# A feed-forward turned and multiplied four tiles behind, and a state space in four like parts with its gate product on GpSimd

## Chip, cores and metric

One Trainium2 chip, all 8 of its cores, one program on each. Every core computes the first three of the four layers' parts for all 4096 tokens and then the last attention and the experts for its own 512 tokens. No core waits for another in the stages treated here. The metric is the device time in microseconds (us) of the slowest core.

## Reference

Four parts, each on a layer-normalized input and added to x (4096 tokens, 256 features, float32). What is computed in the two parts that matter:

```python
# feed-forward: blocks of 16 values are rounded to FP4 (E2M1) with a scale of their own
gate = fp4_linear(x, w_gate)            # 256 -> 704
y = fp4_linear(x, w_up)                 # 256 -> 704
h = jax.nn.silu(gate) * y
return fp4_linear(h, w_down)            # 704 -> 256, both sides quantized

# state space
xi, z = jnp.split(x @ W_in, 2, axis=-1)                 # 256 -> 2 x 512
proj = xi @ W_xp                                        # 512 -> 1 + 64 + 64
delta = jax.nn.softplus(proj[..., :1])
B, C = proj[..., 1:65] @ W_B, proj[..., 65:] @ W_C      # 64 -> 512 each
h = scan(exp(delta * A), B * xi)                        # h_t = a_t h_(t-1) + b_t
y = (C * h + D * xi) * jax.nn.silu(z)
return y @ W_out                                        # 512 -> 256
```

Ahead of them stands a linear attention with a second-order feature map, behind them a softmax attention and a mixture of experts. They are not changed.

## The kernel before

Stages follow each other: the linear attention, `ffn`, `state_space`, keys and values, softmax attention, output and experts. Every engine runs its own list of instructions, written out by hand, and waits on semaphores (`wait_ge`) whose counts say how many steps of another engine are done. A float32 product is made of three matmuls of rounded halves (`multiply`, L102 to L104: high by high, rest by high, high by rest); so each operand needs a copy by ScalarE (the high half) and a difference by VectorE or GpSimd (the rest).

**Feed-forward** (`ffn`, 32 tiles of 128 tokens). A *joint job* j quantizes, in one set of buffers, the normalized input of tile j (256 columns) and the products silu(gate) × up of tile j − AHEAD (704 columns): 960 columns in most jobs, 256 in the first ones, 704 in the last. Its steps: maximum of a block, scale, inverse (VectorE, L1022 to L1033), normalize (GpSimd, L1037), two ScalarE steps that make the unit of rounding (`units`, L1041 and L1043), round up (VectorE, L1048), round down and dequantize (GpSimd, L1053 and L1057). There are three sets of buffers (`SETS`) and two output tiles `quant_out`; the dequantizing of job j waits until job j − 2's output has been turned. GpSimd's order is normalize j, then round down and dequantize j − 1. TensorE's round i: `turn_product(i)` (six transposes, L1307), `gate_up(i + MULTIPLIED)` (24 matmuls of 352 columns), `turn_input(i + AHEAD)` (L1282), `down(i)`. Both turns read the output of job i + AHEAD. VectorE makes the product of a tile (`products`, L1152) as soon as its `gate_up` is done. Before, `AHEAD, MULTIPLIED = 4, 3` (L1065). From the seventh or eighth job on GpSimd splits, after every third job, a piece of the state space's weights (L1372), seven in all.

**State space** (`state_space`, 8 blocks b of 512 tokens; the 512 inner features in 4 parts m of 128). PSUM: `ps_m` has four banks, bank m holds in turn the projection xi(m), the gate projection z(m), and, for m = 2 and 3, the inputs of the next block's parameters; `ps_p` holds B and C of one part; `ps_t` the turned inputs or the outputs. Per part m VectorE does `state_input` (B × xi), `scan`, `state_output` (C × h), `skip` (+ D × xi) and `gate` (× silu(z), L1684). `parameters(b, m)` on TensorE (L1504) overwrites `ps_p` and waits for the part's `state_output` before it. ScalarE copies xi out of PSUM, makes silu(z) (L1625), the softplus and the decay `ab` (Exp, Ln and Exp, each with a table load of its own, and one for Silu), the high halves of the outputs (L1590) and of the turned inputs. GpSimd normalizes the inputs two blocks ahead (`norm`, L1417, one buffer `xn`) and makes the rests of the outputs (L1745). TensorE's order of one block was

```python
parameters(b, 0)
inputs_of_parameters(b + 1)
parameters(b, 1)
project_xi(b + 1, 0..2)
parameters(b, 2); output(b - 1, (0, 1))
parameters(b, 3); project_xi(b + 1, 3); output(b - 1, (2, 3))
project_gate(b + 1, 0..1); turn(b + 2); project_gate(b + 1, 2..3)
```

`project_xi(b, 2)` waits for `bc_rest`, `project_xi(b, 3)` for `lin_ready`, since these read the banks; `inputs_of_parameters(b + 1)` waits until ScalarE has read z(3) and z(2) of block b out of their banks.

## Time and profile before

| what | us |
|---|---|
| median of 3 runs | 1782.51 |
| lowest, highest | 1779.34, 1921.36 |
| the profiled execution | 1781.02 |
| its span, slowest core | 1779.3 |
| the other cores' spans | 1769.4 to 1778.7 |

The profiled execution's time is that of the whole launch on the slowest core; its span runs from the first to the last instruction in the profile. All times inside the trace count from the span's start. PE is TensorE (its entries overlap, since matmuls are pipelined), PEld its weight loads, DVE VectorE, ACT ScalarE, POOL GpSimd. In lines of the timeline the brackets at the end tell how long the engine had been idle and what released it.

### The profile page before, as it was taken

Reading aid. Unit: us, or ns where it says so; the run is one execution under the profiler, and the core shown is the slowest. Engines: PE = TensorE matmul, PEld = TensorE weight load, DVE = VectorE, ACT = ScalarE, POOL = GpSimd, SP = SyncE. Lnnn points to the kernel's source line nnn. Section 1 sums busy time; section 2 is a strip of 40 time slices with the busy share of each in tenths; the row PEclk is TensorE's granted clock in tenths of the full one; section 3 lists DMA queues with packets and bytes.
Section 4 is the critical chain, followed back from the end, with each engine's and each line's share of the span. In section 5 each row is a group of like instructions: output and inputs, shape, how many; then the busy total and the mean of one; then the engine's idle time right before and its main releaser. Section 6 shows DMA issues by size and latency. Waiting matters only on the chain. (4 is left out here: it accounts for less than half of the span.)

```text
span 1779.3 us, 54434 instructions; the slowest of 8 cores (1769.4 to 1779.3 us)
## 1 busy us (share of the span) xinstructions
PE 1616.7 (91%) x23846; PEld 1187.8 (67%) x23846; DVE 1364.7 (77%) x2296; ACT 944.8 (53%) x1441; POOL 357.5 (20%) x266
## 2 busy tenths in 40 slices
PE   6999999999999999789999789997687999999977
PEld 4777778777777777678889767676672444444433
DVE  5888778787777777567777558888577999999727
ACT  5444444444444444366555365643561778777851
POOL 1000000000000000178887515533200000000000
PEclk9999999999999999799999899998895999999989
DMA  5000000000000000300000000000145333333000
GB/s 159 3 3 15 15 14 15 15 13 15 15 12 3 4 3 4 102 1 1 1 1 1 22 0 1 1 1 1 45 171 90 52 58 58 58 58 61 2 1 12
DMA packets 33755, 49.28 MB, mean 28 GB/s; under 512 B 6968, under 2 KB 25152, under 8 KB 32064
## 3 DMA queue, kind: packets, MB, share of 16 engines
q1 hardware_dynamic: 33520, 45.80, 11.3%
q8 instruction: 190, 3.11, 0.7%
q14 instruction: 45, 0.37, 0.1%
HBM read 32.21 MB, written 12.32 MB: 25 GB/s over the span
## 5 line engine op out<-in xcount | busy, mean ns | idle before, releaser
L2165 DVE TENSOR_REDUCE soft_pm<-soft_ring 128x1 f32<-128x1024 f32 x256 | 310.4, 1222 | 31.2 <-PE soft_ring L2229 25.1
L2151 ACT ACTIVATE x_X<-soft_ring 128x1024 f32<-128x1024 f32 x256 | 262.1, 1025 | 100.8 <-PE soft_ring L2239 98.0
L562 ACT ACTIVATE tay_qaT<-tay_ring 128x512 f32<-128x512 f32 x128 | 69.6, 596 | 209.6 <-PE tay_ring L654 209.5
L2266 PE MATMUL soft_acc<-x_X,x_V 128*32 128x256 f32 x2048 | 164.7, 394 | 1.7 <-ACT x_X L2151 0.8
L572 ACT ACTIVATE tay_pk<-tay_sc 128x1024 f32<-128x1024 f32 x64 | 65.7, 1027 | 88.3 <-PE tay_ob L111 88.0
L2239 PE MATMUL soft_ring<-soft_q,soft_k 50*128 50x512 f32 x384 | 95.9, 496 | 0.0
L2229 PE MATMUL soft_ring<-soft_k,soft_q 48*128 48x512 f32 x384 | 89.2, 463 | 1.9 <-DVE soft_pm L2165 1.9
L2266 PEld LDWEIGHTS soft_acc<-x_X,x_V 128*32 128x32 f32 x2048 | 40.5, 108 | 67.8 <-issue 60.4
L798 POOL TENSOR_TENSOR tay_piece<-tay_piece,tay_inv 128x256 f32<-128x256 f32 (+1 forms) x18 | 11.0, 612 | 367.4 <-DVE tay_inv L794 367.4
L111 PE MATMUL tay_jn<-tay_vt,tay_ka 128*32 128x65 f32 x3968 | 76.8, 222 | 2.1 <-DVE tay_S L459 2.0
L111 PE MATMUL tay_ob<-tay_S,tay_qaT 128*32 128x65 f32 x3968 | 72.0, 220 | 7.2 <-issue 7.0
L426 DVE SCALAR_TENSOR_TENSOR tay_pk<-tay_pk,tay_mask 128x1024 f32<-128x1024 f32 x64 | 77.5, 1211 | 0.0
L102 PE MATMUL tay_ring<-tay_wo_high,tay_yT_high 128*128 128x256 f32 x256 | 76.0, 297 | 1.5 <-DVE tay_yT_rest L382 1.5
L2417 POOL MEMSET moe_before<- 128x64 f32 x1 | 0.2, 152 | 382.6 <-POOLq L2299 382.6
L1745 POOL TENSOR_TENSOR ssm_yT_rest<-ssm_y,ssm_yT_high 128x512 fp32r<-128x512 f32 x30 | 51.3, 1742 | 126.7 <-ACT ssm_yT_high L1590 126.7
L2239 PEld LDWEIGHTS soft_ring<-soft_q,soft_k 50*128 50x128 f32 x384 | 35.7, 183 | 61.3 <-issue 37.5
L111 PEld LDWEIGHTS tay_jn<-tay_vt,tay_ka 128*32 128x32 f32 x3968 | 61.5, 109 | 22.6 <-issue 18.6
L1152 DVE TENSOR_TENSOR ffn_src<-ffn_sg,ffn_u 128x704 f32<-128x704 f32 x32 | 28.4, 887 | 60.9 <-PE ffn_u L104 60.9
L111 PE MATMUL tay_ob<-tay_vt,tay_pk 128*32 128x65 f32 x4096 | 72.4, 221 | 1.6 <-issue 1.6
L1053 POOL TENSOR_TENSOR ffn_v<-ffn_v,ffn_e 128x960 f32<-128x960 f32 (+2 forms) x36 | 73.2, 2035 | 0.0
L103 PE MATMUL tay_ring<-tay_wo_rest,tay_yT_high 128*128 128x256 f32 x256 | 72.6, 284 | 0.0
L104 PE MATMUL tay_ring<-tay_wo_high,tay_yT_rest 128*128 128x256 f32 x256 | 72.4, 283 | 0.0
(427 smaller groups left out, 4775.3 us busy)
## 6 DMA issues: line engine op xcount, KB each, us to landing
soft_k<-k SPq DMA_DIRECT2D x72, 128.0 KB, 4.0
k<-x_parts SPq DMA_DIRECT2D x16, 512.0 KB, 4.3
x_X<-in_x SPq DMA_DIRECT2D x3, 1024.0 KB, 17.2
quantized<-tay_piece SPq DMA_DIRECT2D x18, 128.0 KB, 1.7
ffn_quant<-quantized SPq DMA_DIRECT2D x6, 384.0 KB, 7.0
soft_q<-q SPq DMA_DIRECT2D x72, 32.0 KB, 3.7
x_k<-k SPq DMA_DIRECT2D x18, 128.0 KB, 3.8
x_we<-in_We SPq DMA_DIRECT2D x8, 256.0 KB
```

The costliest lines, as they stand in the source:

```text
L102: pe.matmul(out, a_high, b_high, start=start, stop=False)
L103: pe.matmul(out, a_high, b_rest, start=False, stop=False)
L104: return pe.matmul(out, a_rest, b_high, start=False, stop=stop)
L111: last = pe.matmul(out[c:c + Q], lhsT[:, c:c + Q], rhs, start=start, stop=stop, skip_group_check=True)
L426: dve.scalar_tensor_tensor(p, p, 1.0, mask[:, :].unsqueeze(1).to_broadcast([P, HALF, P]), ALU.add, ALU.mult).then_inc(masked, 1)
L562: act.activation(own[:, :, r * PAIR:r * PAIR + PAIR, :], ring[:, BANK["a", n, part], :].rearrange("p (j c t) -> p j c t", j=2, t=P), ACT.S ...
L1053: self.done(pool.tensor_tensor(self.flat(self.w.v), self.flat(self.w.v), self.flat(self.w.e), ALU.subtract))
L2151: act.activation(pk[:, t % 2, 2 * half:2 * half + 2, :], ring[:, SLOT["sc", t, half], :, :], ACT.Exp).then_inc(exp_done, 1)
L2165: dve.tensor_reduce(pm[h % 2][:, qt, kb:kb + 1], ring[:, SLOT["max", h, qt, kb], :, :], axis=AX.XY, op=ALU.max).then_inc(max_done, 1)
L2229: last = pe.matmul(to[:, r, :], qst[i][rows, qt * P:qt * P + P], kst[i][rows, kb * BLK:kb * BLK + BLK], start=True, stop=True)
L2239: last = pe.matmul(to[:, r, :], kst[h % SLOTS][rows, key:key + P], qst[h % SLOTS][rows, :], start=True, stop=True)
L2266: last = pe.matmul(acc[h % 2][CG * j:CG * j + CG, QUERIES[part]], g.V[:, tile, h, :], pk[:, t % 2, j, QUERIES[part]], start=s == 0 and par ...
```

## The change

In the feed-forward two constants grow by one. In the state space all of a block's projections are moved between its own parameter steps: gates 1 to 3 of block b are projected after `parameters(b, 0)` instead of in block b − 1; `turn(b + 2)` goes between them; the inputs of the parameters and the projections of xi of the next block follow. ScalarE's list is put together anew (`front`, `gate`; the high halves of the outputs in two pairs, the first pair of block b ahead of the decay of block b + 1, the second behind the first Silu of block b + 1). VectorE loses the gate product; its adds and statistics of a block come in two halves, after parts 2 and 3. GpSimd gets the gate product, its `norm` goes one block further ahead (`b + 3`), and it makes rests pair by pair; at the end it makes two rests behind the last gate product, and VectorE the other two as before. Waits that count blocks move along (`x_done`, `x_rest`).

```diff
@@ ffn
-    AHEAD, MULTIPLIED = 4, 3
+    AHEAD, MULTIPLIED = 5, 4
@@ state_space, tensor: turn(b)
-                    if b >= 3:
-                        pe.wait_ge(x_done, (b - 2) * 2)
+                    if b >= 4:
+                        pe.wait_ge(x_done, (b - 3) * 2)
@@ output(b, tiles)
-                    pe.wait_ge(x_rest, min(b + 3, NB))
+                    pe.wait_ge(x_rest, min(b + 4, NB))
@@ order of TensorE
                 project_xi(0, 2)
+                project_gate(0, 0)
                 project_xi(0, 3)
-                project_gate(0, 0)
-                project_gate(0, 1)
                 turn(1)
-                project_gate(0, 2)
-                project_gate(0, 3)
                 for b in range(NB):
                     more = b < NB - 1
                     parameters(b, 0)
+                    project_gate(b, 1)
+                    project_gate(b, 2)
+                    if b + 2 < NB:
+                        turn(b + 2)
+                    project_gate(b, 3)
+                    parameters(b, 1)
                     if more:
                         inputs_of_parameters(b + 1)
-                    parameters(b, 1)
-                    if more:
-                        for m in range(3):
-                            project_xi(b + 1, m)
+                        project_xi(b + 1, 0)
+                        project_xi(b + 1, 1)
                     parameters(b, 2)
                     if b >= 1:
                         output(b - 1, (0, 1))
+                    if more:
+                        project_xi(b + 1, 2)
                     parameters(b, 3)
-                    if more:
-                        project_xi(b + 1, 3)
                     if b >= 1:
                         output(b - 1, (2, 3))
                     if more:
                         project_gate(b + 1, 0)
-                        project_gate(b + 1, 1)
-                        if b + 2 < NB:
-                            turn(b + 2)
-                        project_gate(b + 1, 2)
-                        project_gate(b + 1, 3)
+                        project_xi(b + 1, 3)
@@ scalar
+                def front(b):
+                    act.wait_ge(d_ready, b * 2 + 1)
+                    act.activation(dl[0][:, :], ps_m[:, 3, :], ACT.Abs).then_inc(softplus, 1)
...
+                    for m in range(3):
+                        copy_xi(b, m)
+                    if b > 0:
+                        high_of_outputs(b - 1, 0)
+                    act.wait_ge(lin_ready, b + 1)
+                    if b >= 2:
+                        act.wait_ge(h_ready, (b - 1) * NI)
+                    act.activation(ab[b % 2][:, :], dl[0][:, :], ACT.Exp, scale=na[:, 0:1]).then_inc(ab_ready, 1)
+                    copy_xi(b, 3)
...
+                front(0)
+                turned_inputs(1)
                 for b in range(NB):
                     if b >= 2:
                         act.wait_ge(y_ready, (b - 1) * NI)
+                    gate(b, 0)
                     if b > 0:
-                        high_of_outputs(b - 1)
-                high_of_outputs(NB - 1)
+                        high_of_outputs(b - 1, NI // 2)
+                    for m in range(1, NI):
+                        gate(b, m)
+                    if b + 2 < NB:
+                        turned_inputs(b + 2)
+                    if b + 1 < NB:
+                        front(b + 1)
+                for m0 in (0, NI // 2):
+                    high_of_outputs(NB - 1, m0)
@@ vector
                     for m in range(NI):
                         state_input(b, m)
                         scan(b, m)
-                        if m == 1 and more:
+                        if b == 0 and m == 0:
+                            rest_of_inputs(1)
+                        if m == 1 and b + 2 < NB:
+                            rest_of_inputs(b + 2)
+                        if m == 2 and more:
                             rest_of_bc(b + 1)
+                        if m == 3 and more:
+                            step(b + 1)
                         state_output(b, m)
-                        if m == 3 and b > 0:
-                            add(b - 1, 1)
                         skip(b, m)
-                        gate(b, m)
-                        if m == 1 and more:
-                            step(b + 1)
-                        if m == 2 and b > 0:
-                            add(b - 1, 0)
-                    if b > 0:
-                        statistics(b - 1)
-                    if b + 2 < NB:
-                        rest_of_inputs(b + 2)
+                        if m >= 2 and b > 0:
+                            add(b - 1, m - 2)
+                            statistics(b - 1, m - 2)
@@ gpsimd
                 norm(pool, 1)
+                norm(pool, 2)
                 for b in range(NB):
-                    if b + 2 < NB:
-                        norm(pool, b + 2)
-                    rest_of_outputs(b)
+                    if b > 0:
+                        rest_of_outputs(b - 1, 2)
+                        rest_of_outputs(b - 1, 3)
+                    gate(b, 0)
+                    if b + 3 < NB:
+                        norm(pool, b + 3)
+                    gate(b, 1)
+                    gate(b, 2)
+                    if b < NB - 1:
+                        rest_of_outputs(b, 0)
+                        rest_of_outputs(b, 1)
+                    gate(b, 3)
+                for m in range(NI // 2):
+                    rest_of_outputs(NB - 1, m)
```

## Rows read from the trace of the kernel before

**Rows 1.** Busy time by stretch; columns: stretch, length, then busy us (instructions), clock, DMA.

```profile
729.60:774.98 45.38, 31.55 (x149) 27.72 (x150) 26.02 (x71) 25.54 (x55) 18.75 (x19) 0.74 0.35 99
...
774.98:991.12 216.14, 202.58 (x1403) 192.94 (x1402) 164.49 (x308) 125.57 (x228) 178.19 (x93) 1.00 0.00 1
...
991.12:1012.50 21.38, 14.01 (x90) 12.40 (x89) 10.49 (x23) 4.80 (x13) 9.08 (x6) 0.84 0.00 0
...
1012.50:1038.71 26.21, 21.77 (x102) 17.86 (x102) 8.54 (x24) 17.17 (x24) 7.48 (x7) 0.87 0.14 36
...
1062.65:1226.34 163.69, 150.59 (x834) 116.60 (x833) 137.44 (x173) 92.35 (x131) 72.25 (x44) 1.00 0.00 1
```

**Rows 2.** VectorE's gate product in order of time; start, duration, instruction, idle before.

```profile
876.14 0.89 DVE L1152 TENSOR_TENSOR ffn_src<-ffn_sg,ffn_u 128x704 f32<-128x704 f32 x1 [1.74 <-PE ffn_u L104]
...
883.68 0.89 DVE L1152 TENSOR_TENSOR ffn_src<-ffn_sg,ffn_u 128x704 f32<-128x704 f32 x1 [1.69 <-PE ffn_u L104]
...
891.86 0.89 DVE L1152 TENSOR_TENSOR ffn_src<-ffn_sg,ffn_u 128x704 f32<-128x704 f32 x1 [1.68 <-PE ffn_u L104]
...
983.94 0.89 DVE L1152 TENSOR_TENSOR ffn_src<-ffn_sg,ffn_u 128x704 f32<-128x704 f32 x1 [1.91 <-PE ffn_u L104]
...
991.12 0.89 DVE L1152 TENSOR_TENSOR ffn_src<-ffn_sg,ffn_u 128x704 f32<-128x704 f32 x1 [1.87 <-PE ffn_u L104]
```

**Rows 3.** TensorE's turns in order of time, feed-forward, steady part and end.

```profile
875.88 0.38 PE L1282 MATMUL ffn_t<-all_ident,ffn_quant_out 128*128 128x128 f32 x2
...
878.87 0.87 PE L1307 MATMUL ffn_h<-all_ident,ffn_quant_out 128*128 128x128 f32 x6 [0.29 <-POOL ffn_quant_out L1057]
...
986.31 0.87 PE L1307 MATMUL ffn_h<-all_ident,ffn_quant_out 128*128 128x128 f32 x6
...
999.72 1.54 PE L1307 MATMUL ffn_h<-all_ident,ffn_quant_out 128*128 128x128 f32 x6 [5.58 <-POOL ffn_quant_out L1057]
```

**Rows 4.** Groups of GpSimd's instructions, 774.98 to 991.12: count, busy us, mean ns, idle.

```profile
L1053 POOL TENSOR_TENSOR ffn_v<-ffn_v,ffn_e 128x960 f32<-128x960 f32 x27 | 61.3, 2270 | 0.0
...
L1057 POOL TENSOR_TENSOR ffn_quant_out<-ffn_v,ffn_scale 128x960 f32<-128x960 f32 x27 | 49.3, 1827 | 4.8 <-POOL ffn_v L1053 4.7
...
L1037 POOL TENSOR_TENSOR ffn_v<-ffn_src,ffn_inv 128x960 f32<-128x960 f32 x25 | 45.8, 1832 | 27.6 <-DVE ffn_inv L1033 27.6
...
L1372 POOL TENSOR_TENSOR w_w_in_rest<-w_raw_in,w_w_in_high 128x512 fp32r<-128x512 f32 x4 | 8.8, 2211 | 0.0
```

**Rows 5.** GpSimd in order of time, one dequantizing step.

```profile
876.98 1.83 POOL L1057 TENSOR_TENSOR ffn_quant_out<-ffn_v,ffn_scale 128x960 f32<-128x960 f32 x1 [0.17 <-POOL ffn_v L1053]
```

**Rows 6.** Groups of VectorE's instructions, 1062.65 to 1226.34 (six blocks).

```profile
L1665 DVE TENSOR_TENSOR_SCAN ssm_hs<-ssm_ab,ssm_hs,ssm_bx 128x512 f32<-128x512 f32 x24 | 37.1, 1545 | 1.4
L1684 DVE TENSOR_TENSOR ssm_y<-ssm_y,ssm_sz 128x512 f32<-128x512 f32 x24 | 22.4, 935 | 0.8
...
L1655 DVE TENSOR_TENSOR ssm_bx<-ssm_p,ssm_xi 128x512 f32<-128x512 f32 x24 | 16.4, 684 | 8.3 <-PE ssm_p L1504 8.3
```

**Rows 7.** The tiles' views, whole stage: duration ns min/median/max, first and last start.

```profile
L1665 DVE TENSOR_TENSOR_SCAN ssm_hs<-ssm_ab,ssm_hs,ssm_bx x32: 1282/1474/1854, 1040.5 to 1243.6; 128x512 f32<-128x512 f32 x32
...
L1745 POOL TENSOR_TENSOR ssm_yT_rest<-ssm_y,ssm_yT_high x30: 1272/1740/2203, 1064.0 to 1248.4; 128x512 fp32r<-128x512 f32 x30
```

**Rows 8.** Waits of 1062.65 to 1226.34: us in total, times, longest us.

```profile
PE ssm_m L102 <- DVE ssm_bc_rest L1644: 8.8, 6, 1.5
...
PE ssm_p L1504 <- DVE ssm_bx L1670: 3.7, 6, 0.6
```

**Rows 9.** TensorE in order of time, start of the state space.

```profile
1034.95 1.04 PE L1442 MATMUL ssm_t<-all_ident,ssm_xn 128*128 128x128 f32 x8
```

**Rows 10.** Groups of GpSimd's instructions, the same six blocks.

```profile
L1417 POOL TENSOR_SCALAR ssm_xn<-x_X,all_mean,all_rstd 128x256 f32<-128x256 f32 x20 | 31.2, 1571 | 0.0
```

**Rows 11.** Groups of ScalarE's instructions, the same six blocks.

```profile
L1590 ACT ACTIVATE ssm_yT_high<-ssm_y 128x512 fp32r<-128x512 f32 x24 | 13.1, 623 | 0.0
...
L1603 ACT ACT_TABLE_LOAD x6 | 7.7, 1283 | 0.1
```

More of the change, by code:

```diff
@@ L1582, in copy_xi, with high_of_outputs, gate @@
                     act.activation(xi[b % 2][:, m, :], ps_m[:, m, :], ACT.Copy).then_inc(xi_read, 1)
[L1584 removed]
+                def high_of_outputs(b, m0):
                     if b > 0:
                         act.wait_ge(o_ready, b * TPB)
[L1588 removed]
+                    for m in range(m0, m0 + 2):
                         act.wait_ge(y_ready, b * NI + m + 1)
                         act.activation(yT.high[:, m, :], y[:, m, :], ACT.Copy).then_inc(y_high, 1)
[L1592 to L1598 removed]
+                def gate(b, m):
+                    act.wait_ge(z_made, b * NI + m + 1)
+                    act.activation(sz[b % 2][:, m, :], ps_m[:, m, :], ACT.Silu).then_inc(z_read, 1)
+                def front(b):
                     act.wait_ge(d_ready, b * 2 + 1)
@@ L1690, in add, with statistics @@
                     dve.tensor_tensor(x, x, out, ALU.add).then_inc(x_done, 1)
-                def statistics(b):
-                    for j in range(TPB):
-                        dve.wait_ge(x_done, b * 2 + j // 2 + 1)
+                def statistics(b, bank):
+                    for j in range(2 * bank, 2 * bank + 2):
+                        dve.wait_ge(x_done, b * 2 + bank + 1)
                         dve.bn_stats(g.six[:, b * TPB + j, :], g.X[:, b * TPB + j, :])
@@ L1707, in _ @@
                 step(0)
-                rest_of_inputs(1)
                 for b in range(NB):
@@ L1741, in _, with rest_of_outputs, gate @@
             def _(pool):
-                def rest_of_outputs(b):
-                    for m in range(NI if b < NB - 1 else NI // 2):
-                        pool.wait_ge(y_high, b * NI + m + 1)
-                        pool.tensor_tensor(yT.rest[:, m, :], y[:, m, :], yT.high[:, m, :].bitcast(F32), ALU.subtract
-                                           ).then_inc(y_rest, 1)
+                def rest_of_outputs(b, m):
+                    pool.wait_ge(y_high, b * NI + m + 1)
+                    pool.tensor_tensor(yT.rest[:, m, :], y[:, m, :], yT.high[:, m, :].bitcast(F32), ALU.subtract
+                                       ).then_inc(y_rest, 1)
+                def gate(b, m):
+                    pool.wait_ge(skip_ready, b * NI + m + 1)
+                    pool.wait_ge(z_read, b * NI + m + 1)
+                    pool.tensor_tensor(y[:, m, :], y[:, m, :], sz[b % 2][:, m, :], ALU.mult).then_inc(y_ready, 1)
                 norm(pool, 1)
+                norm(pool, 2)
                 for b in range(NB):
-                    if b + 2 < NB:
-                        norm(pool, b + 2)
-                    rest_of_outputs(b)
+                    if b > 0:
[12 more added lines that the diff above has]
+                    rest_of_outputs(NB - 1, m)
 def load_projections(nc, g, a, st):
```

28 lines of the change are left out of this document (7 added, 21 removed).

## The prediction

> **What bounds the kernel now.** The span is 1779.3 us. A pipelined TensorE can look busy and still be waiting, so I cut the span at the stages that the change touches and first read busy time stretch by stretch [rows 1], then the instructions in order of time, then the waits. The feed-forward takes 282.9 us (729.6 to 1012.5), its 28 steady tiles 216.14 of them; of the state space, blocks 1 to 6 take 163.69 (27.28 each), behind a start of 26.21 and a first block of 23.94. Nothing else is edited, and each core does both stages for all tokens, so what they save comes off the end.
>
> Feed-forward: I followed the gate product that VectorE makes once per tile [rows 2]. Its distance is mostly 7.54 us, 8.18 us in seven tiles (883.68 to 891.86), and 7.18 us at the end. TensorE's first work of a round, the turn of the quantized products, waits 0.29 us for GpSimd's last step at 878.87 and for nothing at 986.31, where the distance is 7.18 [rows 3]. So with no wait TensorE needs 7.18 us per tile, and the rest of 216.14 − 28 × 7.18 = 15.1 us is a loop: product n, maximum, inverse, three GpSimd steps, turn n, then input products n+3. It closes over three tiles, because MULTIPLIED is 3.
>
> State space: per block TensorE waits for VectorE's bc_rest (8.8 us in six blocks) and for its state output (3.7 us) [rows 8]. VectorE is busy 137.44 of 163.69 us [rows 1], 22.9 per block, so the two engines hand the wait to each other.
>
> **The change, feed-forward.** With 4 instead of 3, the same loop closes over four tiles. Its length is 3 × 7.54 = 22.6 us, so it would allow 5.7 us per tile. What is late next is TensorE at 7.18. GpSimd's steps on a tile are 2.27 + 1.83 + 1.83 us, with 0.2 of gaps 6.1; in seven tiles a split of state space weights of 2.21 follows ([rows 4]; three groups of it, one shown), so over three tiles it needs (3 × 6.1 + 2.2) / 3 = 6.8, under 7.18. It falls up to 1.1 us behind in a split tile; the path through ScalarE's unit and input copy has about that much room, so I charge 1 us in all (0 to 4). Quantized output still has two buffers: GpSimd's step j now waits for the input turn of j−2, which ends 0.12 us after the product of a round begins (875.88 + 0.38 against 876.14 [rows 2, 3]), while that step starts at 876.98 [rows 5], 0.84 after it and, with rounds of 7.18 instead of 7.6, some 1.3 after it: over 1 us of cover. If that were gone, the next normalizing would be queued behind that wait, and the product's whole chain behind it.
> - Steady tiles: −15.1 + 1.
> - Start: one more input-only job before tile 0. VectorE has four instructions of 26.02/71 = 0.37 us, ScalarE three of 25.54/55 = 0.46 [rows 1]: +1.4. In return the first products come back from GpSimd under the fourth tile's multiplications; I take 1.0 of it back (an estimate; −2 to +2 for the pair).
> - Tail: TensorE idles 5.58 us before the turn at 999.72 [rows 3] at the end of the pipeline. One more tile's turn and down product (7.18 less some 4.0 of gate/up, 3.2 us) moves into that hole. The last job's latency stays, so only the order of the last three down products shortens: 21.38 [rows 1] to about 19.7, −1.7 (−3 to 0). The 3.2 us are in the 28 periods already.
>
> Sum −15.4, bounds −19 to −6.
>
> **The change, state space.** *VectorE loses the gate product*: 24 of mean 0.935 us in six blocks, 3.7 per block [rows 6]; that leaves 22.9 − 3.7 = 19.2 us. *GpSimd gains it*. No row shows this product there; the nearest, of the same shape and two SBUF inputs, runs 1.27 us at least, 1.74 in the median, 2.20 at most [rows 7]. I take 1.74, since VectorE is nearly always busy beside it. GpSimd then has 8 × 1.74 + 4 × 1.57 [rows 10] = 20.2 us per block, under TensorE's need. Below 1.27 there is no row, so a gain from it is excluded.
>
> *What VectorE pays*: a scan takes 1.28 us at least, with GpSimd idle, and 1.85 beside its products [rows 7]; the mean is 1.545 [rows 6]. With GpSimd busy most of the block all four go to 1.85: +1.2. VectorE: 20.4 (19.2 to 24), still cover.
>
> *TensorE* has the same instructions in another order. Minus its waits a block is 27.28 − 12.5/6 = 25.2 us. A projection (six matmuls of 512 columns) takes 1.4 us (worked out under Start), so by columns inputs_of_parameters takes 2.8 and half an output (24 of 256) 2.9 with its changeover; parameters take 0.9 to 1.1, what is left. With the gates of the block spread between parameters 0 and 1, 4.2 + 0.8 us of work covers input, scan and output on VectorE (0.68 [rows 6] + 1.85 + as much again as the input = 3.2 and handover). Between parameters 1 and 2 lie inputs_of_parameters and two projections, 5.7. Between 2 and 3: the first output half (2.9 us) ahead of project_xi 2, which waits for bc_rest, queued behind input and scan: 0.9 + 0.7 + 1.85 + 0.7 = 4.1 from the start of parameters 2, against 0.9 + 2.9 = 3.8. A wait of 0.3 us is left of today's 1.5. Last, bank 3: inputs_of_parameters(b+1) needs ScalarE's Silu of m=3, projected just ahead of parameters 1. That Silu stands behind two high copies (0.62 each [rows 11]) which wait for GpSimd's gate product of m=3, itself behind two rests; these start only when the second output half is done. With 1.74 us each the chain ends 0.1 to 0.3 us ahead of need; I charge 0.2. The four table loads of 1.28 us per block [rows 11] stay four, and none stands in that chain later than today's. So per block +0.5 of new waits: −12.5 + 3.0 = −9.5 for six blocks (−13 to +3).
>
> *Start*: turn(1) at 1034.95 and parameters 0 at 1038.71 [rows 1, 9] are 3.76 us apart, two projections and the turn of 0.9, so 1.4 us a projection. Three of them now follow parameters 0: −4.2, and −0.3 for waits met earlier. Block 0, from its parameters 0 on: two gates to 3.7; turn(2) waits until GpSimd, released by turn(1), has normalized block 2, to 5.2; gate 3 and parameters 1 to 7.5; inputs_of_parameters and two projections (5.7) to 13.2; parameters 2 to 14.1; with no output half here project_xi 2 waits for bc_rest until 16.9, 2.8 us; it and parameters 3 take until 19.2; step is done at 22.0 and project_xi 3 at 23.4. That is about the 23.94 of today (1038.71 to 1062.65 [rows 1]): −0.4. *Tail*: the last gate product and two rests run on GpSimd one behind another where VectorE and GpSimd shared them: −0.5 (−3 to +3).
>
> Sum −4.5 − 0.4 − 9.5 − 0.5 = −14.9, bounds −21 to +3.
>
> Together −30.3. The profiled execution took 1781.02 us (1779.3 of span, 1.7 around it): 1750.7. The median of the runs is 1.5 above it: **1752 us**.
>
> **A rule that speaks against it.** Scans and the skip have two SBUF inputs and now meet GpSimd nearly all the time. The rows show 0.57 us added to a scan beside a stream of products, less than half a GpSimd product. The Trainium skill (SBUF — State Buffer, "Who interferes with whom") says that such a pair shares a read port under an exclusive lock: the later one blocks for the whole instruction. By that rule the result is rival 2. The mean of the scans in the trace speaks against a full block each time.
>
> **Rivals.**
> 1. *Better*: no wait at all in either stage. −17.5 in the first, 12.5 + 4.9 + 1 in the second: 1782.5 − 36 = 1747 or a little less. For it: the waits that I charge are guesses of tenths. Against: the two paths just named meet within 0.3 us. 0.15.
> 2. *VectorE blocked behind GpSimd in full*: four scans and four skips each 1.27 us later: 19.2 + 8 × 1.27 = 29.4 us, minus what they already hold (4 × 0.27), 28.3 per block. VectorE bounds, 1.0 us worse than before: 1782.5 − 15.4 − 4.5 + 7 = 1770. For: scans at 1.85. Against: the row mean. With half of it, 1760. 0.15.
> 3. *Feed-forward meets the two output buffers or late GpSimd* and stays at 7.5: 1782.5 − 2 − 14.9 = 1766. For: only 1.3 us of cover and GpSimd at 95%. Against: 7.18 already seen late in the stage. 0.12.
> 4. *Slower*: the chain second output half, two rests and the gate product on GpSimd, high copies, Silu, bank 3. It holds three GpSimd products; 2 us each is where it meets TensorE, and above that each us costs 3 per block. At 3.6 us a product, seven blocks give back 20 us and the kernel is no faster; at 4 us, 7 × (25.5 + 5.9 − 27.3) − 19.9 = +9: 1791. For: nothing above 2.20 in the rows. 0.03.
>
> That the steps stay in effect unchanged is excluded: both edits alter what a wait counts.
>
> **Numbers.** Forecast 0.55, rivals 0.15, 0.15, 0.12, 0.03. The range 1742 to 1770 takes in rivals 1 to 3. A difference of 2% (35.7 us, about what a measurement of this kernel tells from no change) lies at 1746.9: faster 0.18, within 0.80, slower 0.02.
>
> **What would show it.** Right: gate products in the feed-forward 7.2 us apart with no wait at the turn; first parameters of blocks 25.5 to 26 apart; VectorE idle 4 us per block; start of the state space 4.5 shorter. Wrong: turn waits left; scans over 2 us; TensorE waiting for Silu by more than 0.5 us per block; GpSimd's gate product over 2.2 us.

## The result, and the profile after

The changed kernel took 1758.93 us (median of 4 runs, 1758.36 to 1762.94), 0.9873 of the kernel before (95% interval 0.9852 to 0.9893): 22.6 us less where 30.3 were forecast, and under the 2% that the forecast took as the bound of a clear change. Its profiled execution took 1757.0 us of span on the slowest core. Runs disturbed on one die are left out of every ratio here.

Stage lengths tell more than the ratios. The table has, from each trace, the median over the eight cores; a stage runs from its first instruction on VectorE to that of the next, and "steady" is the time from the fourth gate product (L1152) to the last.

| us | feed-forward | start | steady | tail | state space |
|---|---|---|---|---|---|
| before | 283.5 | 45.85 | 216.0 | 21.6 | 248.95 |
| after | 279.5 | 43.4 | 215.9 | 19.75 | 230.8 |

Of the two stages' 22.2 us, 18.15 are the state space's. The feed-forward's steady part, for which I had forecast −14.1, gave nothing. The busy time by stretch on core 1, the slowest; start, steady part and tail of the feed-forward, then start and blocks 1 to 6 of the state space, against [rows 1]:

```profile
733.05:776.45 43.40, 29.39 (x143) 25.69 (x144) 26.00 (x71) 24.05 (x53) 18.74 (x21) 0.76 0.35 104
776.45:992.31 215.86, 206.92 (x1385) 191.03 (x1383) 185.94 (x307) 126.67 (x228) 178.36 (x94) 1.00 0.00 1
992.31:1012.51 20.20, 16.17 (x114) 14.43 (x113) 12.41 (x28) 5.74 (x16) 9.06 (x6) 0.92 0.00 1
1012.51:1033.83 21.32, 17.20 (x82) 14.18 (x83) 7.34 (x23) 13.38 (x19) 4.84 (x4) 0.84 0.17 44
1060.21:1208.62 148.41, 148.41 (x835) 115.41 (x834) 113.06 (x149) 91.97 (x131) 84.87 (x64) 1.00 0.00 1
```

In the last line TensorE is busy for all of the six blocks; its waits [rows 8] are gone, and a block takes 24.73 us. In the second line VectorE (third pair) is busy 185.9 us where it had been busy 164.5, with as many instructions (307 and 308) in the same length. That is the clue. The groups of VectorE and GpSimd in the steady part, first the round-up and GpSimd's normalizing before (core 0), then the changed kernel (core 1). The entry "(+1 forms)" says that jobs of 256 or 704 columns are counted too:

```profile
L1048 DVE SCALAR_TENSOR_TENSOR ffn_v<-ffn_v,ffn_e 128x960 f32<-128x960 f32 (+1 forms) x28 | 38.6, 1377 | 0.0
L1037 POOL TENSOR_TENSOR ffn_v<-ffn_src,ffn_inv 128x960 f32<-128x960 f32 (+1 forms) x28 | 50.0, 1785 | 32.8 <-DVE ffn_inv L1033 32.8
```

```profile
L1048 DVE SCALAR_TENSOR_TENSOR ffn_v<-ffn_v,ffn_e 128x960 f32<-128x960 f32 (+1 forms) x28 | 60.9, 2175 | 0.0
...
L1152 DVE TENSOR_TENSOR ffn_src<-ffn_sg,ffn_u 128x704 f32<-128x704 f32 x29 | 25.3, 873 | 6.3 <-PE ffn_u L104 5.2 <-issue 1.1
...
L1182 DVE TENSOR_TENSOR ffn_xqT_rest<-ffn_t,ffn_xqT_high 128x256 fp32r<-128x256 f32 x28 | 11.9, 424 | 21.8 <-ACT ffn_xqT_high L1232 21.8
...
L1037 POOL TENSOR_TENSOR ffn_v<-ffn_src,ffn_inv 128x960 f32<-128x960 f32 (+1 forms) x29 | 51.3, 1767 | 33.4 <-DVE ffn_inv L1033 33.4
```

The depth did what it should at one point: the gate product waits 5.2 us in all for its matmuls, where it had waited 1.7 to 1.9 us in each tile [rows 2]. But the round-up L1048 has a mean of 2.18 us where it had 1.38, which makes up the 21 us that VectorE is busier (60.9 against 38.6 in all), and GpSimd still idles for the inverse, 33.4 us (32.8 before; the 27.6 of [rows 4] are those of the jobs of 960 columns alone). One tile of the changed kernel in order of time, VectorE, then GpSimd:

```profile
872.75 0.42 DVE L1182 TENSOR_TENSOR ffn_xqT_rest<-ffn_t,ffn_xqT_high 128x256 fp32r<-128x256 f32 x1 [0.62 <-ACT ffn_xqT_high L1232]
...
873.21 2.31 DVE L1048 SCALAR_TENSOR_TENSOR ffn_v<-ffn_v,ffn_e 128x960 f32<-128x960 f32 x1
875.44 0.51 DVE L1033 RECIPROCAL ffn_inv<-ffn_scale 128x60 f32<-128x60 f32 x1
...
872.67 1.83 POOL L1057 TENSOR_TENSOR ffn_quant_out<-ffn_v,ffn_scale 128x960 f32<-128x960 f32 x1 [0.17 <-POOL ffn_v L1053]
876.03 1.83 POOL L1037 TENSOR_TENSOR ffn_v<-ffn_src,ffn_inv 128x960 f32<-128x960 f32 x1 [1.53 <-DVE ffn_inv L1033]
...
882.04 2.22 POOL L1372 TENSOR_TENSOR w_w_params_rest<-w_raw_params,w_w_params_high 128x512 fp32r<-128x512 f32 x1
```

The round-up starts 0.54 us after the dequantizing L1057 and ends 1.02 us after it; the inverse (0.51) stands behind the round-up on VectorE, and GpSimd's next normalizing waits for it, 1.53 us. So a tile is GpSimd's three steps with their gaps, 6.06 us, and 1.53 of idle: the measured 7.58. A splitting (L1372) fills the gap and is itself 2.22 us long. Two theories had to be told apart. *Lock* (theory A in the expectations for the feed-forward): VectorE's round-up and GpSimd's instruction exclude each other, so the later of the two waits, and its wait is counted in its duration. I call such an instruction held. *Copy* (theory B): nothing excludes anything, and all depends on how late ScalarE's input copy (L1232) comes.

In the state space, the groups of blocks 1 to 6, against [rows 6, 7, 10]:

```profile
L1745 POOL TENSOR_TENSOR ssm_yT_rest<-ssm_y,ssm_yT_high 128x512 fp32r<-128x512 f32 x24 | 34.2, 1447 | 31.5 <-ACT ssm_yT_high L1587 31.5
L1674 DVE TENSOR_TENSOR_SCAN ssm_hs<-ssm_ab,ssm_hs,ssm_bx 128x512 f32<-128x512 f32 x24 | 31.8, 1325 | 1.4
L1751 POOL TENSOR_TENSOR ssm_y<-ssm_y,ssm_sz 128x512 f32<-128x512 f32 x24 | 30.9, 1289 | 33.0 <-DVE ssm_y L1687 33.0
...
L1417 POOL TENSOR_SCALAR ssm_xn<-x_X,all_mean,all_rstd 128x256 f32<-128x256 f32 x16 | 21.3, 1340 | 0.0
```

The product takes 1.29 us on GpSimd (I had taken 1.74), and scans became shorter, 1.325 in the mean where it was 1.545 (I had taken 1.85). Block 0 got longer; TensorE's waits there on core 1:

```profile
PE ssm_m L102 <- DVE ssm_bc_rest L1653: 2.8, 1, 2.8
PE ssm_m L102 <- DVE w_raw_params L1658: 1.6, 1, 1.6
```

### The profile page after: what moved, and what is told of

The parts are those of the page before. It is cut to its first block and busy times, and to the rows that moved or that the text cites. A ratio compares the mean times of both kernels' runs of the same rounds, so it can differ in the third digit from the quotient of the medians.

```text
span 1757.0 us, 54452 instructions; the slowest of 8 cores (1746.4 to 1757.0 us)
## 1 busy us (share of the span) xinstructions
PE 1614.9 (92%) x23846; PEld 1180.8 (67%) x23846; DVE 1358.1 (77%) x2268; ACT 945.3 (54%) x1443; POOL 386.7 (22%) x301
## 5 line engine op out<-in xcount | busy, mean ns | idle before, releaser
L111 PE MATMUL tay_ob<-tay_SB,tay_qbT 128*32 128x260 f32 x992 | 70.5, 383 | 4.1 <-issue 3.9
L1053 POOL TENSOR_TENSOR ffn_v<-ffn_v,ffn_e 128x960 f32<-128x960 f32 (+2 forms) x37 | 73.1, 1976 | 0.0
L1037 POOL TENSOR_TENSOR ffn_v<-ffn_src,ffn_inv 128x960 f32<-128x960 f32 (+2 forms) x37 | 59.4, 1605 | 53.0 <-DVE ffn_inv L1033 53.0
```

The source lines that it names most:

```text
L111: last = pe.matmul(out[c:c + Q], lhsT[:, c:c + Q], rhs, start=start, stop=stop, skip_group_check=True)
L1053: self.done(pool.tensor_tensor(self.flat(self.w.v), self.flat(self.w.v), self.flat(self.w.e), ALU.subtract))
```

## The experiments

The same measures for each kernel; ratio to the kernel before on the same chip, with its interval. The changed kernel's two ratios differ by 0.0014 and most intervals are wider than that, so a stage length decides where it can.

| kernel | ratio | feed-forward | start | steady | tail | state space |
|---|---|---|---|---|---|---|
| after | 0.9873 [0.9852, 0.9893] | 279.5 | 43.4 | 215.9 | 19.75 | 230.8 |
| e18_after_again | 0.9887 [0.9858, 0.9916] | 279.85 | 43.45 | 215.9 | 20.4 | 229.6 |
| e1_ffn_only | 0.9998 [0.9975, 1.002] | 281.35 | 44.95 | 215.95 | 20.45 | 248.5 |
| e2_ssm_only | 0.99 [0.9877, 0.9922] | 282.8 | 45.45 | 216.1 | 21.35 | 231.0 |
| e3_inverse_first | 0.9826 [0.9797, 0.9854] | 268.75 | 43.65 | 205.9 | 19.15 | 230.85 |
| e4_copy_first | 0.9832 [0.9733, 0.9932] | 264.9 | 40.7 | 204.0 | 20.45 | 230.75 |
| e17_copy_again | 0.9803 [0.978, 0.9825] | 264.5 | 40.25 | 204.0 | 20.45 | 230.6 |
| e9_inverse_and_copy | 0.9813 [0.9797, 0.9828] | 268.25 | 39.95 | 207.9 | 20.5 | 230.8 |
| e10_copy_filler | 0.9804 [0.975, 0.9857] | 273.55 | 42.0 | 211.2 | 20.6 | 230.0 |
| e15_copy_stats | 0.989 [0.9868, 0.9911] | 280.35 | 42.0 | 216.8 | 20.85 | 230.9 |
| e11_copy_shallow | 0.9915 [0.9899, 0.993] | 284.9 | 46.9 | 216.3 | 21.7 | 229.8 |
| e12_copy_split | 0.9806 [0.9749, 0.9862] | 268.9 | 40.3 | 208.0 | 20.6 | 229.75 |
| e5_split_vector | 0.9851 [0.9798, 0.9904] | 278.65 | 43.4 | 214.7 | 20.5 | 230.25 |
| e7_gate_back | 0.989 [0.9837, 0.9942] | 281.1 | 44.3 | 216.0 | 20.5 | 235.5 |
| e14_gate_only | 0.9959 [0.9936, 0.9982] | 282.45 | 45.1 | 216.1 | 21.35 | 238.5 |
| e13_gate_twice | 0.9909 [0.9893, 0.9925] | 279.45 | 43.5 | 215.9 | 19.75 | 232.8 |

**Each half of the change alone.** e1_ffn_only is the kernel before with `AHEAD, MULTIPLIED = 5, 4`; e2_ssm_only is the changed kernel with `4, 3`.

> The kernel before with the two feed-forward constants alone (5 and 4 for 4 and 3). Theory A: the tile's period is set by GpSimd and VectorE, whose round-up (two SBUF inputs) runs only when GpSimd's dequantizing has ended, with inverse and GpSimd's next normalizing queued behind it: 6.06 + 1.5 = 7.57 us, and 8.17 in the seven tiles with a weight split; depth plays no part. Then gate products stay 7.58 and 8.17 us apart, and only the start of the stage gains: 2 to 4 us, about 1779. Theory D (depth is the bound, as I forecast): 7.2 us apart, about 1767.

> The changed kernel with the feed-forward's constants back at 4 and 3: the state space alone. If the parts add up, 3 to 4 us above the changed kernel, 1762, ratio 0.989 to 0.990, and the state space 229 to 231 us as in the changed kernel. If the deeper feed-forward were worth its 15 us somewhere that I don't see, 1774.

The gain is the state space's. The depth alone takes 2 us off the feed-forward's start and tail and nothing off its steady part.

**Round-up and inverse: lock or copy?** e3_inverse_first makes the inverse ahead of the round-up on VectorE, e4_copy_first puts ScalarE's input copy ahead of the unit steps.

```diff
@@ e3, vector
-                    order = scaled, turned, scaled, before, scaled, added, added, out
+                    order = scaled, turned, scaled, scaled, before, added, added, out
@@ e4, scalar
+                    if part >= AHEAD - 1 and 0 < i + AHEAD < NT:
+                        input_copy(i + AHEAD)
                     joint(units, i + AHEAD + MULTIPLIED - 1)
                     if part < AHEAD - 1:
                         weight_highs(act, *share(part))
-                    if 0 < i + AHEAD < NT:
+                    if part < AHEAD - 1 and 0 < i + AHEAD < NT:
                         input_copy(i + AHEAD)
```

> The changed kernel with VectorE's inverse ahead of its round-up. Theory A has two outcomes by who gets in first when the dequantizing ends. Round-up first: normalizing follows at +1.02, period 6.06 + 1.02 = 7.1, TensorE at 7.18 bounds, 21 tiles x 0.4 = 8 us less, 1751. Normalizing first: round-up waits for it too (over 3.5 us long), inverse to normalizing to round-up closes at about 7.75: 4 us more, 1763. Either way GpSimd's wait of 1.53 us before normalizing shrinks and the round-up's length changes. Theory B: no difference.

> The changed kernel with ScalarE's input copy ahead of its two unit steps. Theory B (the copy stands behind the units, so VectorE's rest of inputs waits 0.62 us for it and sends everything late): period 0.6 us shorter, 17 us less, 1742. Theory A: VectorE's wait goes, its round-up starts 0.6 us earlier and lasts 0.6 us longer, ending 1.02 us after the dequantizing as before; period 7.57, no difference (1759, +-2).

Both took 10 to 12 us off the steady part. e3 refutes copy alone, which had it unchanged. e4 refutes the lock as I had put it (VectorE always the one held), which had e4 unchanged; copy had asked 17 us of it. In time order e4 shows why (core 0; round-up and inverse, then dequantizing and normalizing):

```profile
880.22 1.16 DVE L1048 SCALAR_TENSOR_TENSOR ffn_v<-ffn_v,ffn_e 128x960 f32<-128x960 f32 x1 [1.02 <-ACT ffn_e L1043]
881.29 0.52 DVE L1033 RECIPROCAL ffn_inv<-ffn_scale 128x60 f32<-128x60 f32 x1
...
880.40 2.67 POOL L1057 TENSOR_TENSOR ffn_quant_out<-ffn_v,ffn_scale 128x960 f32<-128x960 f32 x1 [0.17 <-POOL ffn_v L1053]
883.03 1.83 POOL L1037 TENSOR_TENSOR ffn_v<-ffn_src,ffn_inv 128x960 f32<-128x960 f32 x1
```

The round-up starts 0.18 us ahead of the dequantizing and takes 1.16; now the dequantizing is the one held, 2.67 instead of 1.83. That costs GpSimd 0.84 where the other order cost it 1.53: 6.85 us a tile. Three tiles with one splitting (1.30, undisturbed) make 3 × 6.85 + 1.30 = 21.85 us; measured are 7.18 + 7.19 + 7.44 = 21.8. In e3 the dequantizing starts first, so the round-up is held. When it gets its turn it holds the normalizing, which the early inverse has already released. In e3's view by tile (min/median/max ns) the normalizing is the long one:

```profile
L1037 POOL TENSOR_TENSOR ffn_v<-ffn_src,ffn_inv x37: 621/2614/2752, 730.5 to 977.4; 128x960 f32<-128x960 f32 x27, 128x256 f32<-128x256 f32 x5, 128x704 f32<-128x704 f32 x5
...
L1048 DVE SCALAR_TENSOR_TENSOR ffn_v<-ffn_v,ffn_e x37: 361/1673/2025, 733.0 to 981.1; 128x960 f32<-128x960 f32 x27, 128x256 f32<-128x256 f32 x5, 128x704 f32<-128x704 f32 x5
```

The refined theory: who starts first runs, and the other is held until it has ended. To test it, e4's round-up was held back by spare work on VectorE ahead of it, in e10_copy_filler a memset, in e15_copy_stats a statistics instruction.

```diff
                 def round_up(j):
-                    job(j, AFTER_UNIT).round_up(dve)
+                    J = job(j, AFTER_UNIT)
+                    J.wait(dve)
+                    dve.memset(idle[:, 0:384], 0.0)
+                    J.round_up(dve)
@@ e15 in place of the memset
+                    dve.bn_stats(idle[:, :], g.X[:, NT - 1, :])
```

> The kernel of e4_copy_first, with work added: each round-up of an input on VectorE has a memset of 384 columns of a spare tile right ahead of it, behind the same waits, which holds the round-up back by some 0.4 us. The copy of the inputs stays ahead on ScalarE, as in e4. Theory A (whichever of VectorE's round-up and GpSimd's instruction starts first runs, the other is held to its end): the round-up starts behind GpSimd's dequantizing again, so it is back near 2.0 to 2.3 us a piece, the inverse behind it comes late, GpSimd idles for it, and the period is again 7.4 to 7.6 us: some 20 us above e4, near 1759. Theory B (only how early ScalarE's copy is matters, VectorE has idle time to hide 0.4 us): round-up stays at 1.2 to 1.4 us, period 7.2, the time is e4's, 1740 to 1745.

> The kernel of e4_copy_first with work added: behind the waits of each round-up of an input VectorE makes one spare statistics instruction (256 columns, 0.43 us, which has the same duration in every trace so far, whatever GpSimd does), and only then the round-up. In e10_copy_filler the memset in that place began 0.07 us before GpSimd's dequantizing, and the dequantizing was held (3.00 us, against 2.67 in e4_copy_first and 1.83 undisturbed) until the round-up behind it had ended: so either a memset takes part in the lock, or the round-up wins whatever starts first. Theory A (who starts first; statistics take no part): the round-up now begins behind the dequantizing, lasts 2.0 to 2.3 us, GpSimd idles 1.0 to 1.5 us for the inverse, the period is 7.4 to 7.6, the time from the fourth to the last product 210 to 216 us against 204. Rival (round-up wins): the dequantizing is stretched to 3.0 us, round-up 1.1 to 1.2, and the stretch is that of e10_copy_filler, 211, with tiles of 7.18 wherever no splitting stands.

e10 met neither forecast: 211.2 us. Its order of time, and below that e15's (both core 0):

```profile
885.32 0.38 DVE L1172 MEMSET ffn_idle<- 128x384 f32 x1 [1.15 <-ACT ffn_e L1043]
885.62 1.09 DVE L1048 SCALAR_TENSOR_TENSOR ffn_v<-ffn_v,ffn_e 128x960 f32<-128x960 f32 x1
...
885.38 3.01 POOL L1057 TENSOR_TENSOR ffn_quant_out<-ffn_v,ffn_scale 128x960 f32<-128x960 f32 x1 [0.17 <-POOL ffn_v L1053]
```

```profile
886.71 0.43 DVE L1172 BATCH_NORM_STATS2 ffn_idle<-x_X 128x6 f32<-128x256 f32 x1 [0.50 <-ACT ffn_e L1043]
887.05 2.68 DVE L1048 SCALAR_TENSOR_TENSOR ffn_v<-ffn_v,ffn_e 128x960 f32<-128x960 f32 x1
...
886.89 1.83 POOL L1057 TENSOR_TENSOR ffn_quant_out<-ffn_v,ffn_scale 128x960 f32<-128x960 f32 x1 [0.17 <-POOL ffn_v L1053]
890.25 1.82 POOL L1037 TENSOR_TENSOR ffn_v<-ffn_src,ffn_inv 128x960 f32<-128x960 f32 x1 [1.53 <-DVE ffn_inv L1033]
```

In e10 the memset starts 0.06 us before the dequantizing, which is then held through memset and round-up: 3.01. In e15 VectorE begins with an instruction that holds nobody, 0.18 us before the dequantizing; that one starts its work, 1.83, and the round-up, 0.16 us behind it, takes 2.68 and brings the old 1.53 of idle back: 7.58 a tile, 216.8 us. So the round-up doesn't always win; who is first decides. (216.8 is just past the 216 that theory A allowed.) The early copy is not enough by itself: e15 has it and lost all of e4's gain. Nor did VectorE merely lack room for 0.43 us more: it sat idle for 0.50 us ahead of the spare instruction, and then its round-up took 1.5 us longer than in e4.

**Does the depth matter at all, then?** e11_copy_shallow is e4_copy_first with `AHEAD, MULTIPLIED = 4, 3`.

> The kernel of e4_copy_first with inputs four tiles ahead and products three behind, as before the change. Theory A (depth does nothing for the steady tile, the lock and the inverse behind it do all): the tiles keep 7.2 to 7.3, fourth to last product 204 to 206 us; only the start and the tail lose the 2 us and 1.6 us that the depth gave the changed kernel; 1745 to 1748. Rival (my forecast's picture, in which a loop over one tile fewer is closed): with the lock avoided the shallow loop is what is left, tiles of 7.5 and more, fourth to last product 210 to 216, time 1752 to 1758.

My theory, that depth does nothing, was wrong, and the forecast's picture came back: 216.3 us. VectorE, GpSimd and TensorE's turn in order of time (core 0):

```profile
880.71 0.89 DVE L1152 TENSOR_TENSOR ffn_src<-ffn_sg,ffn_u 128x704 f32<-128x704 f32 x1 [1.68 <-PE ffn_u L104]
...
883.32 1.75 DVE L1048 SCALAR_TENSOR_TENSOR ffn_v<-ffn_v,ffn_e 128x960 f32<-128x960 f32 x1
...
882.22 1.82 POOL L1057 TENSOR_TENSOR ffn_quant_out<-ffn_v,ffn_scale 128x960 f32<-128x960 f32 x1 [0.17 <-POOL ffn_v L1053]
885.58 1.83 POOL L1037 TENSOR_TENSOR ffn_v<-ffn_src,ffn_inv 128x960 f32<-128x960 f32 x1 [1.53 <-DVE ffn_inv L1033]
...
884.10 0.87 PE L1309 MATMUL ffn_h<-all_ident,ffn_quant_out 128*128 128x128 f32 x6 [1.00 <-POOL ffn_quant_out L1057]
```

The gate product waits 1.68 us for TensorE, as it did before the change, and pushes the round-up 1.1 us behind the dequantizing's start. Wherever in the dequantizing a round-up begins, it ends 1.02 us behind it, and GpSimd idles for the same 1.53 us. That is why the kernels before and after have the same period: before, round-ups begin 0.99 to 1.61 us behind the dequantizing's start (core 1, 869 to 890 us), after, 0.54. The kernel before, core 1, VectorE and then GpSimd:

```profile
871.46 1.25 DVE L1048 SCALAR_TENSOR_TENSOR ffn_v<-ffn_v,ffn_e 128x960 f32<-128x960 f32 x1
872.63 0.51 DVE L1033 RECIPROCAL ffn_inv<-ffn_scale 128x60 f32<-128x60 f32 x1
...
869.87 1.83 POOL L1057 TENSOR_TENSOR ffn_quant_out<-ffn_v,ffn_scale 128x960 f32<-128x960 f32 x1 [0.17 <-POOL ffn_v L1053]
873.23 1.83 POOL L1037 TENSOR_TENSOR ffn_v<-ffn_src,ffn_inv 128x960 f32<-128x960 f32 x1 [1.53 <-DVE ffn_inv L1033]
```

This round-up is late almost by itself: it is held for only 0.09 us of its 1.25, where the changed kernel's is held for 1.15 of its 2.31. Two things made the round-up late: the depth (VectorE waits for TensorE) and ScalarE's copy. Taking away either one alone leaves 216 us (e1, e11), both together give 204.

**GpSimd's splittings on VectorE.** e5_split_vector does it to the changed kernel, e12_copy_split to e4.

```diff
-                splitting = g.ssm.make_rests(pool)
...
+                splitting = g.ssm.make_rests(dve)
...
+                    if i >= MULTIPLIED + 2 and (i - MULTIPLIED) % 3 == 2:
+                        next(splitting, None)
```

> The changed kernel with the one edit that the seven splittings of the state space's weights stand on VectorE instead of GpSimd, behind the last instruction of every third tile; ScalarE's order is as it was. Theory A: the tiles with a splitting go from 8.17 to the 7.57 of all others, 7 x 0.6 = 4.2 us less, 1754 to 1755; no tile gets below 7.5, since the inverse still stands behind a round-up that GpSimd's dequantizing holds. Rival (the splitting on GpSimd sets the phase of the tiles that follow, and without it the loop finds the order of e4 by itself): periods of 7.2 in a part of the tiles, time 1740 to 1750.

> The kernel of e4_copy_first, and in addition the seven splittings of the state space's weights stand on VectorE, one in every third tile behind the last instruction of the tile, where GpSimd had them. Theory A: with the lock avoided GpSimd still has 6.85 + 1.29 = 8.1 us of work in a tile with a splitting, which is why these tiles take 7.4 and more in e4; moved to VectorE, whose tile has over 1 us free, each of the seven such tiles gives back 0.25 to 0.6 us: 2 to 4 us in all, time 1738 to 1742. Rival: VectorE's splitting (two inputs in SBUF) takes part in the same lock and pushes the next round-up behind the dequantizing, so one tile in three goes back to 7.6: time 1745 to 1748, above e4.

e5 gained 1.2 us of the forecast 4.2, e12 lost 4, as its rival had it. On VectorE the splitting takes part in the lock too; in e5:

```profile
874.70 0.81 DVE L1371 TENSOR_TENSOR w_w_in_rest<-w_raw_in,w_w_in_high 128x512 fp32r<-128x512 f32 x1
...
874.92 2.71 POOL L1053 TENSOR_TENSOR ffn_v<-ffn_v,ffn_e 128x960 f32<-128x960 f32 x1
```

The rounding-down L1053 takes 2.71 instead of 2.27, so such a tile is 0.44 longer instead of 0.6: 7 × 0.16 = 1.1. In e12, behind the same 0.81 us, VectorE's next round-up begins 0.12 us behind the dequantizing (868.42 against 868.30, core 0) and is held to 2.72 us.

**State space: order or product?** e7_gate_back has the change's order and VectorE's product, e14_gate_only the old order and GpSimd's product (its rests of the outputs move one block back as well), e13_gate_twice the change and a spare product ahead of each one.

```diff
@@ e7, vector (GpSimd's taken out); e14 the other way round, on the kernel before
                         skip(b, m)
+                        product(b, m)
@@ e14, gpsimd
+                    if b > 0:
+                        rest_of_outputs(b - 1)
+                    gate(b, 0)
                     if b + 2 < NB:
                         norm(pool, b + 2)
-                    rest_of_outputs(b)
+                    for m in range(1, NI):
+                        gate(b, m)
@@ e13, gpsimd
+                    pool.tensor_tensor(idle[:, m, :], y[:, m, :], sz[b % 2][:, m, :], ALU.mult)
```

> The changed kernel with the gate product of the state space stage back on VectorE, right behind the skip of the same part, GpSimd's left out; the four like parts and TensorE's new order stay. Theory G (moving the product away is the gain): VectorE has again 4 x (scan 1.55 + state input 0.7 + state output + skip + product 0.94) a block and sets it, so the six steady blocks go from 24.9 to 27 or so, some 13 us back, time 1770 to 1773. Theory T (the order of TensorE and the even parts are the gain, the product was hidden): 24.9 to 25.5 a block, time within 4 us of the changed kernel, 1757 to 1763.

> The kernel before with the one edit that the state space's gate product is GpSimd's: the parts stay uneven, TensorE's, VectorE's and ScalarE's orders stay as before, GpSimd makes the rests of the outputs of block b - 1 and then the products of block b. e7_gate_back (parts and order of the change, product on VectorE) had a stage of 235.5 us against 230.8 with both and 248.9 with neither. Theory T (the order is most of the gain, the product adds 4 to 5): here 240 to 246 us in the stage, since TensorE's order keeps its stalls at the uneven part. Theory G (VectorE's work sets the block, so the product alone does the most): 231 to 236 us. A third outcome is a stage over 249: four rests and four products in one row on GpSimd, 4 x 1.45 + 4 x 1.3 behind ScalarE's late high halves, hold back the skips.

> The changed kernel with work added: ahead of each gate product GpSimd makes the same product once more into a spare tile (bfloat16), so that a part costs it some 1.3 us more, 5.2 us a block. It had 33.0 + 31.4 us of idle time in the six steady blocks of 149 us, 10.7 us a block. This tests the margin of the forecast's slower rival (a chain of three products, decided from 3.6 us a product; here 2.6 to 3.0). Theory (TensorE is the only bound, margin is real): the stage stays within 1.5 us of 230.8. Rival (the chain skip, product, high half, rest, output sets TensorE's outputs already, or the added instructions hold VectorE by the lock): 1 to 3 us more a block, a stage of 237 to 250 us.

Mean of blocks 1 to 6, from first scan to first scan, median over the cores: 27.28 us before, 25.66 with the order alone (e7), 25.66 with the product alone (e14), 24.73 with both, 25.10 with the product twice (e13). So in these six blocks the two are worth the same, 1.6 us a block, and together 2.55, since then TensorE waits for nothing. The equality is partly chance: e7's mean has one block of 26.7 in it, and its other five take 25.45. Outside these blocks the order gains 3.0 us more. It takes 4.7 off the start (22.4 us to the first scan in e7, 27.1 in e14) and 0.8 off the tail, and block 0 gives 2.5 back (26.2 against 23.8). In the stage the order alone takes 13.4 us off and the product alone 10.4. e7's time (1768 us) and e14's stage (238.5 us) each lie between the ranges that the two theories gave, so neither theory was right. Which part of the order does it (TensorE's, ScalarE's or GpSimd's) no run separates. What is left of waits on TensorE from 1062 to 1210 us, core 0, in e7, e14 and e13:

```profile
PE ssm_p L1504 <- DVE ssm_bx L1679: 3.4, 5, 1.4
```

```profile
PE ssm_p L1504 <- DVE ssm_bx L1670: 4.5, 11, 0.6
```

```profile
PE ssm_m L102 <- DVE ssm_bc_rest L1654: 1.1, 2, 0.9
PE ssm_m L102 <- ACT ssm_sz L1592: 0.5, 1, 0.5
```

In e13 the pair of products takes GpSimd 1.33 + 1.89 = 3.2 us, and a block grows by 0.37. The stage is 2.0 us longer, just past the 1.5 that I had allowed and far from the rival's 237.

**The best version**, e4's kernel once more beside the changed kernel, and e9_inverse_and_copy (`order = scaled, scaled, scaled, turned, before, added, added, out` on top of e4):

> The kernel of e4_copy_first once more, since its ratio had an interval of 2% and the feed-forward stage alone told it from the changed kernel. Theory A with both conditions (order of ScalarE for the lock, depth for TensorE's loop): the stage is again 264 to 267 us, 13 to 15 below the changed kernel, and the time follows in full: 0.978 to 0.981 of the kernel before, 0.0075 to 0.0085 below the changed kernel's ratio. Rival (the shorter stage gives time back in the stages behind it, as a later start of state space on the slow cores would): ratio 0.983 or more.

> The changed kernel itself on the same chip, as the base of the comparison: 0.985 to 0.990 of the kernel before, feed-forward stage 279 to 281 us, state space 230 to 232.

> e4_copy_first with VectorE's steps of the round-up, and the inverse behind it, ahead of the rest of the turned input, so that the round-up begins 0.4 us sooner where it waits for nothing. Theory A: in the steady tile the round-up already wins in e4, so 7.18 stays; gained are only tiles with a splitting (7.4 to 7.7 in e4): 204 becomes 202 to 204 us from fourth to last product, time within 2 us of e4's. Rival (the rest of the turned input is now late, and TensorE waits for it before its products): 7.4 and more in every tile, 207 to 212 us.

The time follows the stage: 0.9803 against 0.9887 is 15 us, the stage is 15.35 shorter. e9 gains nothing on it: 207.9 us steady, 22.4 us for three tiles against 21.8, in the range of its rival (207 to 212). The rival's wait is there: TensorE's weight loads wait for the rest of the turned input, from 790 to 975 us on core 0, and in e4 they don't.

```profile
PEld ffn_g L102 <- DVE ffn_xqT_rest L1182: 5.1, 17, 0.4
```

But e3's pattern is there too: the round-up starts behind the dequantizing, and GpSimd's normalizing is held to 2.75 us. Which of the two costs the 4 us stays open.

## Why the prediction was right and where it was wrong

The total (1752 us) was 7 us too low, by errors that partly cancel: the feed-forward gave 11.4 us less than its sum, the state space 3.3 more. That the total came this near is partly luck.

- *Feed-forward, steady tiles: wrong.* The step that failed is "With 4 instead of 3, the same loop closes over four tiles … so it would allow 5.7 us per tile. What is late next is TensorE at 7.18", with −15.1 + 1. The depth did remove a wait, but two things held the round-up back, and I found one. Behind it GpSimd was next, not TensorE: I summed its steps to 6.8 us per tile and left out the idle time that [rows 4] show on it, 27.6 us before L1037, about 1 us a tile. I took that idle for slack of the slow loop. It was part of GpSimd's own cycle: 1.53 us behind a dequantizing, since VectorE's round-up is held and the inverse stands behind it. The tile stayed at 7.58 us, 8.17 with a splitting, and 33.4 us of idle were still there. Of the 14 us 12 can be had (e4 has 204.0), under the second condition. The bounds were too narrow as well: the terms' own bounds add up to −20.1 and −9.1, not to −19 and −6, and −4.0 was measured.
- *Rival 3* foresaw the tile of 7.5 us that came (its 1766 in all was 7 too high), with the wrong cause: not the output buffers, as e4 and e15 with the same buffers show, and GpSimd was late because it waited for the inverse.
- *The rule weighed* (the Trainium skill, SBUF — State Buffer, "Who interferes with whom": the later one blocks for the whole instruction) I set aside because scans had only 0.57 us more. The feed-forward's rows agree with it: a round-up of 1.16 us takes 2.31 until 1.02 us past the dequantizing's end, a splitting of 1.30 takes 2.22 [rows 4 show 2211 ns]. A mean that is under a full block can come from when the two begin, and need not mean that they share. Rival 2, drawn from the rule, did not come because in the new order scans and products hardly meet: in blocks 1 to 6 of core 1 a product lies beside a scan for 0.06 us in the mean, and scans have a mean of 1.325, 0.22 less than before. What does meet GpSimd more often now is the skip, 0.895 us in the mean where it was 0.775.
- *Feed-forward, start and tail:* +0.4 forecast, −2.45 measured (−0.9 in e1), just past the bound; which of the early waits gave it stays open. Tail −1.7 against −1.85.
- *State space, start:* −4.5 against −4.9, right in its step: fewer projections ahead of parameters 0. *Block 0:* −0.4 against +2.2. The wait of 2.8 us for bc_rest is there to the tenth, but it ends at 17.6 us of the block, not 16.9, and `step` releases project_xi 3 at 23.6 on core 0, the one core that kept its clock, where I had 22.0. On core 1 that is 24.8, since the matmuls after the first wait took 0.63 us instead of 0.39 (below). The lower clock does not explain the loss against the kernel before, which had it in its block 0 too.
- *Six blocks:* −9.5 against −15.3, the mis-sized terms: TensorE's work without waits is 24.73 a block, not 25.2, and the 0.5 of new waits a block did not come, with products at 1.29. Of the first difference 0.1 is idle time that [rows 8] don't list (13.1 us idle in [rows 1], 12.5 of waits); the rest is busy time, and why it shrank stays open. *Tail:* −0.5 against −0.25.
- *Rival 4:* I had priced each us over 2 in a product at 3 us a block, so 3.6 at 3.2 us; e13 puts 3.2 us where 1.29 stood and pays 0.37. The chain has far more room than I gave it.

## What to carry to other kernels

A duration above its row's minimum can be a wait that the profile counts as busy, as it was here; where an elementwise instruction of VectorE and one of GpSimd overlap, line up both ends before saying what an engine "needs". When a loop between engines is made deeper, add up each engine's cycle with the idle time it has now, and ask for every such idle what would have to move for it to go; a gain may need two edits of which neither gives anything alone. Where two instructions must exclude each other, put the one first whose follower is urgent: one step moved forward on ScalarE was worth 12 us here, once the loop was deep enough.

## What the runs showed of the hardware

- VectorE's round-up and GpSimd's dequantizing exclude each other in both directions, by order of start: a round-up 0.18 us ahead has 1.16 us and the dequantizing 2.67 (e4), one 0.54 us behind has 2.31 and the dequantizing 1.83 (after). The held one ends 1.02 us (round-up) or 1.69 us (dequantizing) behind the other, 0.14 less than its own length.
- A memset of 384 columns on VectorE holds GpSimd as well: in e10 the dequantizing, begun 0.06 us behind it and 0.24 ahead of the round-up, takes 3.01 us instead of 2.67. A statistics instruction does not: in e15 the dequantizing, begun 0.18 us behind it, takes its 1.83 us.
- After 2.8 us without work in block 0, TensorE's granted clock on core 1 had a mean of 0.74 over the next 6.6 us, the lower level (1.2 GHz) in part of it, and its matmuls of 512 columns took 0.63 us until 1053.67. On core 0 the same wait was followed by a granted clock of 1.00, and its block 0 was 1.2 us shorter (25.1 against 26.4). The other six cores went as core 1, with 26.0 to 26.3 us. In the kernel before, behind a wait of 2.9 us, core 0 was granted 0.87 in the mean from 1050 to 1062.65.
